# A batched FFT convolution whose transformed images are made in one form by TensorE and VectorE and in the other by GpSimd, with reordered stores and joints

**Profiler page.** How to read it: one execution, slowest core, us unless ns; L and a number is a source line. 1 busy time by engine, 2 the same in 40 slices (tenths; PEclk the granted TensorE clock), 3 DMA queues, 4 the chain that set the end, 5 groups by cost and what they waited for, 6 DMA issues and landing times.

```text
span 1314.6 us, 35441 instructions
## 1 busy us (share of the span) xinstructions
PE 1041.0 (79%) x14578; PEld 694.6 (53%) x14578; DVE 809.9 (62%) x1231; ACT 584.9 (44%) x906; POOL 273.0 (21%) x75
## 2 busy tenths in 40 slices
PE   1577689899999999855999999999999509755544
PEld 0554577677767777523566666666666203211111
DVE  4457878898989988643566666666666206433323
ACT  1036257777777777522555555555555300000000
POOL 1026125566566665610000000000000000000000
PEclk9797789999999999987999999999999759877667
DMA  9888634988888888665776767767675989999996
GB/s 212 210 214 199 198 98 121 240 206 228 219 219 234 221 218 222 156 125 165 187 185 157 170 169 170 180 159 172 164 174 129 249 147 376 347 320 325 310 296 247
DMA packets 176544, 274.07 MB, mean 208 GB/s; under 512 B 16808, under 2 KB 154424, under 8 KB 154744
## 3 DMA queue, kind: packets, MB, share of 16 engines
q1 hardware_dynamic: 175036, 269.81, 76.3%
q10 hardware_dynamic: 1394, 2.51, 0.6%
HBM read 152.07 MB, written 120.21 MB: 207 GB/s over the span
## 4 chain that ended last, share of the span: by engine, by line
PE 53%; DMA 29%; SPq 6%; ACT 5%; issue 4%; DVE 3%; ACTq 0%; DVEq 0%
PE psum L870 10%; PE psum L844 9%; PE psum L730 8%; DMA zv<-inv_r_store 8%; PE psum L788 7%; DMA shared<-in_x 7%; DMA t_store<-x 6%; PE psum L891 5%; PE psum L946 4%; PE psum L759 4%; PE psum L772 3%; DMA out_dram<-res_odd 3%; SPq L564 2%; ACT near L1318 2%; DMA out_dram<-res_ahead 2%
## 5 line engine op out<-in xcount | busy, mean ns | idle before, releaser
L946 PE MATMUL psum<-zv,idft_v_crop 128*98 128x512 f32 x256 | 140.2, 713 | 117.3 <-DMA zv<-inv_r_store 117.3
L1182 DVE STREAM_TRANSPOSE xd<-psum 128x512 f32<-128x512 f32 x256 | 160.8, 686 | 106.2 <-PE psum L844 106.2
L946 PEld LDWEIGHTS psum<-zv,idft_v_crop 128*98 128x98 f32 x256 | 50.0, 201 | 208.4 <-issue 163.1
L788 PE MATMUL psum<-bits,conv_same 128*128 128x196 bf16 x768 | 143.4, 254 | 10.3 <-ACT convc L1347 10.3
L844 PE MATMUL psum<-sa,dft_rv 64*32 64x512 f32 x2048 | 126.9, 602 | 24.3 <-DMA sa<-spec_a_store 24.3
L788 PE MATMUL psum<-near,conv_next 128*128 128x196 bf16 x768 | 143.1, 254 | 0.0
L759 PE MATMUL psum<-u,dft_a_crop 98*128 98x512 f32 x256 | 127.2, 623 | 18.2 <-ACT spec_a L1338 18.0
L1457 POOL TENSOR_TENSOR u<-x,mean 98x2048 f32<-98x2048 f32 x32 | 116.0, 3623 | 106.9 <-DVE mean L1156 106.9
L1447 POOL TENSOR_TENSOR u<-u,rstd 98x2048 f32<-98x2048 f32 x32 | 116.0, 3624 | 90.1 <-DVE rstd L1147 90.1
L730 PE MATMUL psum<-y_parts,x_parts 105*64 105x128 bf16 x4096 | 127.3, 220 | 1.0 <-issue 1.0
L1389 ACT COPY zr<-psum 128x512 f32<-128x512 f32 x128 | 68.8, 589 | 123.5 <-PE psum L891 113.1
(11 more groups left out here) (140 smaller groups left out, 1565.1 us busy)
## 6 DMA issues: line engine op xcount, KB each, us to landing
shared<-in_x SPq DMA_DIRECT2D x60, 784.0 KB
inv_r_store<-zr SPq DMA_DIRECT2D x256, 128.0 KB, 2.9
sa<-spec_a_store SPq DMA_DIRECT2D x31, 1024.0 KB, 6.1
spec_a_store<-spec_a SPq DMA_DIRECT2D x60, 512.0 KB, 9.2
zv<-inv_r_store SPq DMA_DIRECT2D x15, 2048.0 KB, 34.5
t_store<-x SPq DMA_DIRECT2D x32, 784.0 KB
res_odd<-t_store SPq DMA_DIRECT2D x16, 784.0 KB
out_dram<-res_odd SPq DMA_DIRECT2D x16, 784.0 KB
```

The costliest lines, as they stand in the source:

```text
L788: last = nc.tensor.matmul(psum[:, 2 + n % 2, g * TB // 2:(g + 1) * TB // 2].rearrange("p (q a) -> p q a", q=4), taps[:, ky, :], window(til ...
L946: nc.tensor.matmul(psum[0:A, m % 8, :], idft_v_crop[:, n, :], zv[:, g, 8 * n:8 * n + 8, h, :], start=True, stop=True).then_inc(v_inverse, 1)
L1182: last = nc.vector.transpose(xd[:, k % 2, s, :, i * B + 16 * h:i * B + 16 * h + 16, :].rearrange("p w b o -> p b w o"), psum[:, 2 * i + s, ...
```

**Starting point.**

| | before |
|---|---|
| time, median of 3 runs | 1325.23 us (1324.75 to 1327.68) |
| profiled execution, its own time / span | 1316.39 / 1314.6 us |
| TensorE busy / mean granted clock | 1041.0 us (79%) / 0.906 |
| VectorE, ScalarE, GpSimd busy | 809.9, 584.9, 273.0 us |
| DMA moved | 274.07 MB, mean 208 GB/s |

**Reference program.**

```
def _stu_conv(phi, u, n):                       # n = 4096
    Vf = jnp.fft.rfft(phi, n=n, axis=0)
    Uf_p = jnp.fft.rfft(u, n=n, axis=1)
    U_plus = jnp.fft.irfft(Vf[None, :, :, None] * Uf_p[:, :, None, :], n=n, axis=1)[:, :sl]
    ...
def _compute_spectral(u, sigma, phi, Mpp, Mpm):
    U_plus, U_minus = _stu_conv(phi, u, PADDED_SL)
    s = sigma ** SIGMA_POW
    out = jnp.einsum('btkd,k,kde->bte', U_plus, s, Mpp)
    out = out + jnp.einsum('btkd,k,kde->bte', U_minus, s, Mpm)
    return out
...
    x = x + _L0_conv_ref(_gn(x), L0_conv_gamma, L0_conv_beta, L0_conv_W)
    t = _to_tokens(x)
    t = t + _L1_attn_ref(_ln_t(t), L1_attn_k, L1_attn_v)
    t = t + _L1_ffn_ref(_ln_t(t), L1_ffn_sigma, L1_ffn_phi, ...)
```

**Modification.** From the second v on, `transform_r` and `copy_x` make the first form only, in two PSUM banks that alternate by half step. The second form is written by GpSimd (`double_x`): a negated copy of one half of the partitions into the other, and a plain copy the other way. `products` waits for GpSimd. The first v keeps both forms from TensorE. At the first joint two rows of the last images are stored ahead of the rest, both `sa` slots are loaded from them, and the wait for the other stores comes later; the transform of v = 1 follows in the step of v = 0. At the second joint the tiles are placed anew, the residuals t2 of the first images are loaded later, and the first zv group is one transfer instead of twelve. The output stores are issued by ScalarE instead of the sync engine.

```diff
...
+            prt = p2("prt", [P, C * B])
+            zr_even = p2("zr_even", [P, 2, B // 2, C])
+            res_ahead = p2("res_ahead", [P, 4, ROW])
             pr = p2("pr", [P, 2, C, F2])
-            res_ahead = p2("res_ahead", [P, 4, ROW])
-            zr = p2("zr", [P, 2, 2, B // 2, C])
-            prt = p2("prt", [P, C * B])
+            zr = (zr_even, p2("zr_odd", [P, 2, B // 2, C]))
...
+        def x_bank(v, h, i):
+            return 2 * i if isinstance(v, int) and v == 0 else 2 * h
...
-            for first, n, stored in ((0, 1, spec_first), (1, VLO // 2 - 1, spec_stored[1]), (VLO // 2, VLO // 2, spec_stored[1])):
+            def store_last_spec(first, n, stored):
                 for q in range(4):
                     sp.dma_start(spec_dram[first:first + n, spec_rows(q), (B - 2) * C:B * C],
                                  spec_a[q * VLO + first:q * VLO + first + n, 1, :, :, :].rearrange("p r b d -> p r (b d)")).then_inc(stored, 16)
-                if first == 0:
-                    sp.wait_ge(spec_first, 64)
-                    sp.dma_start(sa[:, 0, (B - 2) * C:B * C], spec_dram[0, :, (B - 2) * C:B * C]).then_inc(sa_last, 16)
+            store_last_spec(0, 2, spec_first)
             for k in range(2):
                 sp.wait_ge(t2_stored[k], 16 * B // 2)
-                sp.wait_ge(spec_stored[k], 64 * (B // 4 + k))
+            load_dft_rv(0, 1)
+            sp.dma_start(sa[:, 1, 0:(B - 2) * C], spec_dram[1, :, 0:(B - 2) * C]).then_inc(sa_loaded[1], 16)
+            sp.wait_ge(spec_first, 64)
+            for k in range(2):
+                sp.dma_start(sa[:, k, (B - 2) * C:B * C], spec_dram[k, :, (B - 2) * C:B * C]).then_inc(sa_last[k], 16)
+            store_last_spec(2, 2, spec_second)
+            store_last_spec(4, VLO // 2 - 4, spec_stored[1])
+            store_last_spec(VLO // 2, VLO // 2, spec_stored[1])
+            sp.wait_ge(spec_second, 64)
...
-                due(sp, r_done, 4 * v - 4)
+                due(sp, r_done, 2 * v - 2)
...
+                    sp.wait_ge(spec_stored[1], 64 * (B // 4 + 1))
...
             for k in range(4):
                 step(VLO // 4, k)
-                if k < 2:
-                    sp.wait_ge(prod_done, 4 * (VLO - 2 + 2 * k))
-                    for image in range(4 * k, 4 * k + 4):
+                if k == 0:
+                    sp.wait_ge(prod_done, 4 * (VLO - 2))
+                    for image in range(2):
                         load_t2(0, image)
-                if k == 2:
-                    for slot in range(2):
-                        sp.wait_ge(zr_stored[slot], 128 * ((VLO - slot) // 2))
-                    load_first_group(0, VLO // 2)
-                    load_first_group(VLO // 2, VLO // 2 - 1)
-            sp.wait_ge(zr_stored[1], 128 * VLO // 2)
-            load_first_group(VLO - 1, 1)
+            for image in range(2, 4):
+                load_t2(0, image)
+            for slot in range(2):
+                sp.wait_ge(zr_stored[slot], 128 * VLO // 2)
             def load_group(j, g):
                 due(sp, v_inverse, 32 * j + 8 * g - 24)
-                if not (isinstance(j, int) and j == 0 and g == 0):
-                    sp.dma_start(zv[:, g, :, :, :].rearrange("p r b e -> p (r b e)"),
-                                 one(inv_dram, 4 * j + g).rearrange("o p r w -> (o p) (r w)")).then_inc(zv_loaded[g], 16)
+                sp.dma_start(zv[:, g, :, :, :].rearrange("p r b e -> p (r b e)"),
+                             one(inv_dram, 4 * j + g).rearrange("o p r w -> (o p) (r w)")).then_inc(zv_loaded[g], 16)
+                if isinstance(j, int) and j == 0 and g >= 1:
+                    if g == 1:
+                        sp.wait_ge(prod_done, 4 * VLO)
+                    for image in range(4 if g == 1 else 2 * g + 2, 2 * g + 4 if g < 3 else 8):
+                        load_t2(0, image)
                 if not isinstance(j, int) or 8 * j + 2 * g >= 12:
                     for k in (2 * g, 2 * g + 1):
                         sp.wait_ge(out_stored[k], 16 * j)
                         load_t2(j, k)
-            def store_group(j, g):
-                for h in range(2):
-                    k = 2 * g + h
-                    sp.wait_ge(summed, 32 * j + 4 * k + 4)
-                    sp.dma_start(one(out_rows, 8 * j + k).rearrange("o a n -> (o a) n"), res(j, k)).then_inc(out_stored[k], 16)
-            for g in range(4):
-                load_group(0, g)
-            for g in range(2):
-                store_group(0, g)
-            for g in range(4):
-                load_group(1, g)
-                store_group(0 if g < 2 else 1, (g - 2) % 4)
+            for j in range(2):
+                for g in range(4):
+                    load_group(j, g)
             with sp.Fori(2, B // 8) as j:
                 for g in range(4):
                     load_group(j, g)
-                    store_group(j - 1 if g < 2 else j, (g - 2) % 4)
-            for g in range(2, 4):
-                store_group(B // 8 - 1, g)
...
-                due(pe, xd_ready, 4 * v + 2 * h)
-                if h == 1 and isinstance(j, int) and v == 0:
-                    pe.wait_ge(sa_last, 16)
-                for i in range(2):
+                due(pe, xd_ready, 2 if v == 1 else h if v == 0 else 2 * v + h - 1)
+                if h == 1 and isinstance(j, int) and v < 2:
+                    pe.wait_ge(sa_last[v], 16)
+                for i in range(2 if v == 0 else 1):
                     for s in range(2):
                         image = sa[s * C:(s + 1) * C, k % 2, :].rearrange("p (b q c) -> p q b c", q=2, c=C // 2)
                         for q in range(4):
-                            last = nc.tensor.matmul(psum[q * R:(q + 1) * R, 2 * i + s, :].rearrange("p (b c) -> p b c", c=C // 2),
+                            last = nc.tensor.matmul(psum[q * R:(q + 1) * R, x_bank(v, h, i) + s, :].rearrange("p (b c) -> p b c", c=C // 2),
                                                     dft_rv[s * C:(s + 1) * C, k % 2, (q // 2 * 2 + i) * F2:(q // 2 * 2 + i + 1) * F2],
                                                     image[:, q % 2, 16 * h:16 * h + 16, :], start=True, stop=True)
-                    last.then_inc(r_done, 1)
+                last.then_inc(r_done, 1)
...
             def products(j, k, h):
                 v = 4 * j + k
-                if h == 0:
-                    pe.wait_ge(xd_ready, 4 * v + 4)
+                if h == 0 and v == 0:
+                    pe.wait_ge(xd_ready, 2)
+                elif h == 0:
+                    pe.wait_ge(xd_doubled, 4 * v)
...
-                    if live(j, k, -1):
+                    if live(j, k, -1) and 4 * j + k > 0:
...
+                    if 4 * j + k == 0:
+                        transform_r(0, 1, h)
...
-                for i in range(2):
-                    dve.wait_ge(r_done, 4 * v + 2 * h + i + 1)
+                dve.wait_ge(r_done, 2 * v + h + 1)
+                for i in range(2 if isinstance(v, int) and v == 0 else 1):
                     for s in range(2):
                         last = nc.vector.transpose(xd[:, k % 2, s, :, i * B + 16 * h:i * B + 16 * h + 16, :].rearrange("p w b o -> p b w o"),
-                                                   psum[:, 2 * i + s, :].rearrange("p (b c) -> p b c", c=C // 2))
-                    last.then_inc(xd_ready, 1)
+                                                   psum[:, x_bank(v, h, i) + s, :].rearrange("p (b c) -> p b c", c=C // 2))
+                last.then_inc(xd_ready, 1)
...
+            def store_group(j, g):
+                for h in range(2):
+                    k = 2 * g + h
+                    act.wait_ge(summed, 32 * j + 4 * k + 4)
+                    act.dma_start(one(out_rows, 8 * j + k).rearrange("o a n -> (o a) n"), res(j, k)).then_inc(out_stored[k], 16)
+            for j in range(2):
+                for g in range(4):
+                    store_group(j, g)
+            with act.Fori(2, B // 8) as j:
+                for g in range(4):
+                    store_group(j, g)
...
+            def double_x(j, k):
+                v = 4 * j + k
+                for h in range(2):
+                    pool.wait_ge(xd_ready, 2 * v + h + 1)
+                    due(pool, xd_doubled, 4 * v + 2 * h - 4)
+                    nc.gpsimd.tensor_scalar(xd[0:C, k % 2, :, :, B + 16 * h:B + 16 * h + 16, :].rearrange("p s w b o -> p (s w) (b o)"),
+                                            xd[C:P, k % 2, :, :, 16 * h:16 * h + 16, :].rearrange("p s w b o -> p (s w) (b o)"),
+                                            -1.0, None, ALU.mult).then_inc(xd_doubled, 1)
+                    pool.wait_ge(xd_doubled, 4 * v + 2 * h - 3)
+                    nc.gpsimd.tensor_copy(xd[C:P, k % 2, :, :, B + 16 * h:B + 16 * h + 16, :].rearrange("p s w b o -> p (s w) (b o)"),
+                                          xd[0:C, k % 2, :, :, 16 * h:16 * h + 16, :].rearrange("p s w b o -> p (s w) (b o)")).then_inc(xd_doubled, 1)
```

(18 more changed lines are left out.)

**Outcome.** Run time went down by 7.3%.

The changed kernel took 1238.8 us in the median against 1324.99 us; the ratio is 0.9272 (95% interval 0.9211 to 0.9334), about 96 us off 1325.

The account below looks back on a forecast made before the run. The prediction took TensorE to set the pace in the second part, and transfers in the third. It summed 1325 - 58 - 14 - 8 = 1245 us, with 1226 to 1270 us in 8 of 10 cases.

Parts of the forecast that it names:

- the first joint: Between first and second part: row 1 need no longer wait until all last stores landed, 14 us of gain.
- the half steps: Second part, TensorE's repeating 6.76 us chain: half the transforms' matmuls dropped, 0.94 us in each of 62, 58 us.
- the second joint and the stores: Passage into the third part, and ScalarE's stores: only 8 us of gain together, since postponed loads must still be moved.
- the first two terms: The predicted gains of 58 us from the half steps and 14 us from the first joint.
- the third: The predicted gain of 8 us from the second joint and the stores.
- The term: The predicted gain of 58 us from the half steps, 62 x 0.94 us.
- half of 1.88 us: Image transforms on TensorE in the half steps: dropping half their matmuls saves 0.94 us each.
- GpSimd stayed off the path: Second part: GpSimd's two operations take 1.8 us each, 3.6 us of a 5.8 us half step, narrowly off the path.
- the strongest rival: Second part: GpSimd's operations cost 3.62 us each, half steps about 7.4 us, kernel 1340 us; slower by over 0.2%: 0.05.
- loads put off must be paid for later: Second joint: DMA engines 79% busy, postponed loads move later where transfers also set the pace, so only 8 us gain.

**Why the time came out as predicted, and the split did not.**

The prediction was 1245 us, as 58 us from the half steps, 14 from the first joint and 8 from the second joint and the stores. The total held and its parts did not: the traces give 48, 4 and 40. That the sum came out was luck, 20 us too much in the first two terms against 32 too little in the third.

**The main cause: half of the image transforms left TensorE, which set the pace.** With the second form moved to GpSimd and nothing else changed, the kernel took 1268.4 us, 0.9622 of the time before (0.9477 to 0.9767); from the last outer transform to the last image transform 449.0 us became 401.0. That is the largest share, a little over half of the gain, and nothing of it was given back at the joint that follows (65.0 us against 65.5).

**The term was a little too large.** The step "half of 1.88 us" failed: the remaining half takes 1.02 us, so a half step fell by 0.86 us, from 6.76 to 5.90, not by 0.94. Of the 53 us that this makes in 62 half steps, 48 arrived.

**GpSimd stayed off the path, as argued, with an estimate that was right only in sum, by luck.** I took 1.8 us for each operation from its two-input one of the first part (3,623 ns for 2048 elements). The copy took 1,032 ns and the negated copy 2,766 ns for the same 1024 elements: 3.80 us against 3.6; that each would cost 3.62 us, the strongest rival, did not occur. GpSimd's pair ends 1.5 us before the products need it, and TensorE waited for it once, 1.4 us. The Trainium skill, "GPSIMD Engine Reference", section "Engine selection", says that one-input operations on GpSimd run at roughly line rate; the copy, 1.0 ns an element beside the 1.4 ns of VectorE's transposes here (696 ns for 512), agrees, and the multiplication by -1 does not: 2.7 ns an element, more than the two-input operation's 1.8.

**The first joint was put too high.** I expected the wait for row 1 of the images to vanish, and took 14 us for it. It did vanish, and the wait for row 2 took its place: the load of row 2 is issued behind twelve stores, whose issue took 20 us, and TensorE waits 9.48 us for it. The waits for rows fell from 24.3 to 15.3 us. From the last outer transform to the last image transform the whole change is 3.9 us shorter than the second form alone (397.1 against 401.0), and 6.7 us shorter than with the first joint put back (403.8); with only the residual loads put back, which lie behind this stretch, it was 394.2 us, so the gain is some 4 to 10 us.

**The second joint and the stores were put far too low.** The step that failed is that loads put off must be paid for later, because the DMA engines were 79% busy at the joint. The joint fell from 65.5 to 39.1 us, and the third part did not grow but fell from 228.7 to 215.4. With only the eight residual loads back in their old place the joint took 49.0 us and the third part 215.3: putting those loads off saved 9.9 us at the joint and cost nothing behind it. The busy share did not say what could still be moved: over the third part it was 0.91 at 317 GB/s before and 0.92 at 352 GB/s after.

With all the old transfers back the joint took 67.6 us. So 9.9 us of the 28.5 were loads queued ahead of the last stores, and the other 18.6 came with the first group's twelve pieces. For the first eight of them the queue waited until other stores had landed, and the last stores stood behind them: in the kernel before they were issued 6.8 us after the ones ahead, in 15.72 us, and at once, in 5.23 us, where the first group was one transfer. The kernel's time lost only 15 us by the old transfers, but with some 19 us to either side; so for the twelve pieces it stays open whether the third part would have given part of the 18.6 back. The new placement of the tiles was kept in all runs that put a part back, so what it adds is not shown; alone it does not shorten the joint (67.6 us).

**The third part became shorter by ScalarE's stores.** With the stores back on the sync engine and the joint as changed, the ratio was 0.9493 instead of 0.9339, 20 us, and it lies after the joint, which stayed at 41.4 us. In three traces with ScalarE's stores the third part took 215.3 to 215.8 us, in two with the sync engine's 228.7 and 231.5. The Trainium skill, "DMA: Bandwidth & Descriptors", section "Issuing engines are not separate DMA queues", says that issuing on several engines only saves the sequencer's time, usually little. Here the choice was worth 13 us by these traces and 20 us by the ratios; whether by waits that stood ahead of loads in one queue or by the transfers themselves stays open.

The single steps add up: 50 us (second form alone), 3 (first joint), 15 (second joint), 20 (stores), 88 in all, and 88 for the whole change at its ratio of 0.9339. At the ratio of its first timing, 0.9272, the whole change is 9 us shorter and each part that was put back would count 9 us more. Each ratio has an interval of 8 to 19 us to either side, so the small ones rest on the stretches in the traces, not on the times.

**What to carry to other kernels.**

Where one engine's chain has no gaps, count what leaves it, with the price of the part that stays, and check that the helper is ready with time to spare. Where a queue's in-order waits stand between the last store and the first load, read the order of its issues rather than the busy share of the DMA engines: here a share of 0.95 went with 317 GB/s and one of 0.97 with 392. When several estimates make a sum, a good total is no proof of them; undo the parts one by one.

**What the runs showed of the hardware.**

- Of two GpSimd operations of the same shape (64 x 1024 floats from one half of the partitions to the other), the copy took 1,032 ns and the multiplication by a constant 2,766 ns.
- With half of the matmuls gone, the transform's time on TensorE fell from 1.88 to 1.02 us, not to 0.94.
- The DMA engines' busy share did not follow their throughput: in the third part of the kernel before, 0.97 at 392 GB/s in its first 20 us and 0.95 at 317 GB/s 100 us later; over the whole third part, 0.91 at 317 GB/s before and 0.92 at 352 GB/s after.
